# Expert routing of an early-fusion transformer block: one scan for the prefix sums, one indicator product on ScalarE, expert weights loaded in two halves, four dummy matrix products instead of eight

## The chip, the core and the metric

The kernel runs on one NeuronCore of a Trainium2 chip. A core has a matrix engine (TensorE, in the profile PE for its products and PEld for its weight loads), a vector engine (VectorE, DVE), an activation engine (ScalarE, ACT), a general engine (GpSimd, POOL) and a queue that only issues transfers (SyncE, SP). They run side by side and meet at semaphores. Data lies in an on-chip memory of 128 partitions (SBUF), products land in eight banks of a second one (PSUM), and 16 DMA engines move data to and from the device's main memory. The metric is the time of one execution in microseconds. All data is fp32, but for a few exact small integers in bf16.

## The reference

Four images of 256 tokens and 32 text tokens each go through a tokenizer with two layers of linear attention, a talking-heads attention, a multi-head attention with a mixture of 8 experts (two experts for each token), a joint attention, and a second mixture of 8 experts (one for each token). The change touches the two mixtures only. What they compute, cut to the core:

```python
# first mixture: t is (1152, 192); w1 (8, 768, 192), w2 (8, 192, 768)
logits = t @ gate_w.T + gate_b
top_val, top_idx = jax.lax.top_k(logits, 2)
score = jax.nn.softmax(top_val, axis=-1)
cw = zeros((T, 8)).at[arange(T)[:, None], top_idx].add(score)
for e in range(8):
    he = gelu(t @ w1[e].T + b1[e])
    out = out + cw[:, e:e+1] * (he @ w2[e].T + b2[e])
# second mixture: the same with the one likeliest expert, silu, gate = max(softmax(x @ Wg))
```

## The kernel before, in words

Tokens are held as 12 tiles of 96 partitions (`TT = 12`, `CP = 96`). Both mixtures, `s = 0` and `s = 1`, work in this way. VectorE finds the experts of each token. `route(s)` then sorts the token-expert pairs by expert: pairs of one expert are laid out in tiles ("slots") of 128, and there are 26 slots for the first mixture and 16 for the second. To do so it needs, for every group of 96 pairs (`r` groups: 24 or 12), how many pairs of each expert lie before it.

- TensorE makes two products of the one-hot table `ohr` (lines 781 and 782): with the triangle `tri` the count of earlier pairs within a group, with `ones` the totals of each group.
- VectorE copies both (L1527) and forms the prefix over the groups by doubling steps, five for 24 groups and four for 12, each a copy (L1534) and an addition (L1535). From the last prefix it gets the number of slots of each expert (L1540 to L1546) and with it the expert of each slot, `eid` (L1550 to L1553). Then follow the place of each pair (L1558 to L1563), its slot (L1569 to L1571), its lane within the slot (L1572), an indicator `one` of the slot (L1574), two products of that indicator with the partition number (L1576) and with the group number (L1577), and an indicator of the lane, `place_of` (L1579, 96 x 3072 elements for the first mixture).
- TensorE multiplies the two indicators (L792, one product for each group), which gives the pair that lies in each lane of each slot. VectorE copies the result (L1583) and turns it into row numbers, `slot_row` (L1587 to L1592).
- GpSimd gathers the rows of two slots at a time from the table `tokens` in main memory (L1903). TensorE turns them (L804, L805), VectorE evacuates them (L1614 for `s = 0`, L1617 for `s = 1`), and the loop `two_tiles` starts with the products of L814 (`all_rows`) and L824, followed by the second layer in L851. VectorE copies the first-layer weights of each slot's expert to a fixed place (L1600).

Where TensorE would wait, it makes dummy products of ones, `idle_products(n)` at L415: n products of 128 x 512, each shown as two instructions in the profile. In `mixture(s)` there are five while VectorE routes, and after the product of the indicators 8 for `s = 0` and 3 for `s = 1`. They stand in program order ahead of L804.

SP issues all loads. In the first mixture it waits until the last attention projection has been added, then issues the first-layer weights of all 8 experts (`load_w1`, L1988, 4.6 MB, six transfers), then the two copies of the tokens into the table `tokens` (L2014) and the last four second-layer weights (L1994). The weights lie in columns 0 to 9215 of the buffer `big`. In the multi-head attention before it the same columns hold the turned attention weights, in three buffers `PT` of 5184 columns, of which half a batch element takes one, in turn. The last four second-layer weights and a gather use the same 16 DMA engines; a gather waits for `tokens` and `slot_row`.

Of the kernel before, what the change touches and what calls it, by code (L numbers as in the profile page):

```python
# [12 lines left out]
ACT = mybir.ActivationFunctionType  # L13
# [4 lines left out]
B = 4  # L18
# [57 lines left out]
W1_LOADS = 6  # L76
# [24 lines left out]
def build(nc, a, out):  # L101
    with ExitStack() as ctx:
# [25 lines left out]
        def low_part(n):  # L128
# [40 lines left out]
              for i in range(3)]  # L169
# [67 lines left out]
            .rearrange("p (a n) -> p a n", a=3)  # L237
        tiles_of = sb("tiles_of", [CP, EX])
# [98 lines left out]
        zeros_ready = sem("zeros_ready")  # L337
        spare_zeroed = sem("spare_zeroed")
# [28 lines left out]
        def output_step(u):  # L367

            b, x = divmod(u - (BT + 3), CK * BT)
            if b >= 0 and x < NT + 2 and x != NT:  # L370
                return HG * b, min(x, NT)
            b, x = divmod(u - (CK * BT + 3), CK * BT)
            if b >= 0 and x < 2 * NT + 4:
                G, x = divmod(x, NT + 2)
                if x != NT:
                    return HG * b + 1 + G, min(x, NT)
            return 0, None

# [11 lines left out]
        def _(pe):  # L390
# [385 lines left out]
            def mixture(s):  # L776
# [4 lines left out]
                pe.matmul(ps[0:CP, 0:r * EX], tri, ohr[:, 0:r, :], start=True, stop=True)  # L781
# [6 lines left out]
                pe.wait_ge(in_slots, s + 1)  # L788
                ps = claim(("slots", s), "dve")
# [5 lines left out]
                idle_products((8, 3)[s])  # L795
# [188 lines left out]
        def _(act):  # L984
# [155 lines left out]

            def mixture(s, func):
# [25 lines left out]
            for k in range(CK):  # L1167
                ps = take(("wqk", k))
                act.activation(wqkv96[2][:, k, 0:C], ps[0:CP, 0:C], ACT.Copy).then_inc(act_evac, 1)
            mixture(0, ACT.Gelu)  # L1170
# [36 lines left out]
            evac96(11, batches=[1, 2, 3])  # L1207
            act.wait_ge(gate_e, 2)
# [5 lines left out]
        def _(dve):  # L1214
# [156 lines left out]
            dve.tensor_scalar(lanes[:, :], consts[:, K_LO:K_LO + 128], 128.0, None, ALU.add)  # L1371
            dve.wait_ge(spare_zeroed, 4)
# [143 lines left out]
            def route(s):  # L1516
# [10 lines left out]
                dve.tensor_copy(cnt[:, :, 0:r, :], ps[0:CP, 0:2 * r * EX]  # L1527
                                .rearrange("p (a g e) -> p a g e", a=2, g=r)).then_inc(dve_evac, 1)
# [10 lines left out]
                c3 = cmp[:, 0:EX * NB].rearrange("p (e k) -> p e k", e=EX)  # L1539
                link(dve.tensor_tensor(c3, old[:, r - 1, :].unsqueeze(2).to_broadcast([CP, EX, NB]),  # L1540
                                       consts[:, K_128:K_128 + NB].unsqueeze(1).to_broadcast([CP, EX, NB]),
                                       ALU.is_gt))
# [15 lines left out]
                link(dve.tensor_tensor(new[:, 0:r, :], old[:, 0:r, :], cnt[:, 1, 0:r, :], ALU.subtract))  # L1558
                link(dve.tensor_tensor(new[:, 0:r, :], new[:, 0:r, :], cnt[:, 0, 0:r, :], ALU.add))
# [7 lines left out]
                one = one_tile[:, 0:r * n].rearrange("p (g n) -> p g n", g=r)  # L1567
                of_token = in_tile[:, 0:2 * r * n].rearrange("p (g a n) -> p g a n", g=r, a=2)
# [5 lines left out]
                link(dve.tensor_tensor(one, consts[:, K_S:K_S + n].unsqueeze(1).to_broadcast([CP, r, n]),  # L1574
                                       tile.unsqueeze(2).to_broadcast([CP, r, n]), ALU.is_equal))
                dve.tensor_scalar(of_token[:, :, 0, :], one, consts[:, K_P1:K_P1 + 1], None, ALU.mult)  # L1576
                dve.tensor_tensor(of_token[:, :, 1, :], one,  # L1577
# [3 lines left out]
                    .then_inc(in_slots, 1)  # L1581
                ps = take(("slots", s))
# [12 lines left out]
            def add_experts(s, weights_of_tokens):  # L1595
# [7 lines left out]
                dve.wait_ge(ld_w1[s], 16 * W1_LOADS)  # L1603
# [192 lines left out]
        def _(pool):  # L1796
# [6 lines left out]

            zeros = z[0:64, 0:2, :].rearrange("p i c -> p (i c)")
# [137 lines left out]
        def _(sp):  # L1942
# [39 lines left out]
            def load_w1(s):  # L1982
                for at, dims, first in W1_PARTS:
                    for k in range(CK):
                        lo, hi = max(dims[0], CP * k), min(dims[1], CP * k + CP)
                        if lo < hi:
                            r = at[0] + lo - dims[0]
                            sp.dma_start(w1all[r:r + hi - lo, :, at[1]:at[1] + F // 2],  # L1988
                                         a["ew1"][s, :, lo - CP * k:hi - CP * k, k, first:first + F // 2]
# [10 lines left out]
            for s in range(2):  # L2000
                if s == 0:

                    sp.wait_ge(dve_evac, free_at[("proj", R_P1, B - 1, NT - 1)])
                    load_w1(0)
                    sp.wait_ge(ln_y, B * 8 + B)
                else:

                    sp.wait_ge(gathered[0][0], 16 * CHOICES[0])
                    load_w1(1)
# [118 lines left out]
```

## Time and profile before

| what | value |
|---|---|
| median of 3 runs | 1015.14 us (1014.59 to 1017.35) |
| the profiled execution, its own time | 1015.7 us |
| its span, first to last instruction | 1013.8 us |
| granted TensorE clock over the span | 0.946 |
| PE busy | 933.2 us, 92% |
| DVE busy | 525.4 us, 52% |
| ACT busy | 424.9 us, 42% |
| POOL busy | 258.5 us, 25% |

"Busy" is the time in which an engine executes. "Idle" time of an engine that no one waits for costs nothing. The chain of waits is followed back from the last instruction to what released it, and its shares tell which engine sets the time where. A granted clock of 1.00 is 2.4 GHz and 0.50 is 1.2 GHz. The two routings lie at about 686 to 703 us and 911 to 922 us, the loops over the slots behind them.

### The profile page before, as it was taken

What the parts mean: (1) busy time and instruction counts of PE and PEld (TensorE: products, weight loads), DVE (VectorE), ACT (ScalarE), POOL (GpSimd) and SP (SyncE); (2) the same over time, 40 slices, a digit from 0 to 9 for tenths busy, and PEclk for the clock granted to TensorE, in tenths of its full rate; (3) what the DMA queues carried; (4) which work ended last, traced back from release to release, by engine and by line L of the source; (5) the groups of instructions that cost most, each with busy time, mean ns of one, the idle gap of its engine ahead of it and who ended that gap; (6) DMA issues with size and microseconds to landing.
All of it is one profiled execution on the core that took longest, in us unless ns stands there. A gap on an engine that the chain in (4) does not pass through costs nothing.

```text
span 1013.8 us, 21092 instructions
## 1 busy us (share of the span) xinstructions
PE 933.2 (92%) x7346; PEld 744.0 (73%) x7347; DVE 525.4 (52%) x1676; ACT 424.9 (42%) x1148; POOL 258.5 (25%) x392
## 2 busy tenths in 40 slices
PE   7699799869999999999799999987999998988996
PEld 3359668747888888888576666574899985775996
DVE  0386576584444644546426666567344337466333
ACT  0253464422554454545116666520445542431552
POOL 1100100151332332322023333210454422012431
PEclk9898998979999999999989999986999999988998
DMA  9800000020000000000000000039111119033113
GB/s 351 274 1 1 1 0 1 1 95 0 2 2 2 2 2 2 2 2 2 2 1 1 2 1 2 2 79 281 39 46 43 41 49 225 10 120 130 43 40 86
DMA packets 28060, 50.27 MB, mean 50 GB/s; under 512 B 4476, under 2 KB 21804, under 8 KB 27084
## 3 DMA queue, kind: packets, MB, share of 16 engines
q1 hardware_dynamic: 23756, 40.55, 13.6%
q0 software_dynamic: 4224, 8.66, 2.7%
q8 instruction: 50, 0.82, 0.3%
q14 instruction: 30, 0.25, 0.1%
HBM read 41.13 MB, written 8.06 MB: 49 GB/s over the span
## 4 chain that ended last, share of the span: by engine, by line
PE 81%; DVE 14%; issue 2%; ACT 1%; DMA 1%; POOL 0%; ACTq 0%; DVEq 0%; SPq 0%; POOLq 0%
PE bank L599 12%; PE bank L851 9%; PE bank L608 7%; PE bank L682 6%; PE bank L814 6%; PE bank L617 4%; PE bank L692 3%; PE bank L567 3%; PE bank L824 3%; PE bank L424 3%; PE bank L708 2%; PE bank L415 2%; DVE st L1231 2%; PE bank L458 2%; PE bank L484 2%
## 5 line engine op out<-in xcount | busy, mean ns | idle before, releaser
L599 PE MATMUL bank<-low,qg 96*120 96x288 f32 x464 | 133.4, 410 | 0.5 <-DVE low L1352 0.5
L1819 POOL TENSOR_TENSOR rstd<-ve,mhalf 96x3 f32<-96x3 f32 (+1 forms) x44 | 35.2, 800 | 303.4 <-DVE ve L1237 303.4
L1855 POOL TENSOR_TENSOR qg<-low,wlT 96x240 f32<-96x240 f32 x116 | 68.8, 595 | 161.3 <-PE bank L599 143.7
L1397 DVE TENSOR_REDUCE nm<-bank 120x1 f32<-120x288 f32 x116 | 53.1, 458 | 109.7 <-PE bank L599 108.2
L1065 ACT ACTIVATE pt<-bank,nm 120x288 f32<-120x288 f32 x116 | 58.1, 501 | 108.4 <-DVE nm L1397 107.9
L608 PEld LDWEIGHTS bank<-wms,pt 121*96 121x96 f32 x696 | 84.9, 162 | 16.6 <-issue 0.6
L608 PE MATMUL bank<-wms,pt 121*96 121x120 f32 x696 | 90.1, 265 | 0.4 <-ACT big L1076 0.4
L599 PEld LDWEIGHTS bank<-low,qg 96*120 96x120 f32 x464 | 76.6, 183 | 18.0 <-issue 2.1
L851 PE MATMUL bank<-low,big 128*128 x504 | 87.7, 329 | 0.9 <-ACT big L1151 0.9
L851 PEld LDWEIGHTS bank<-low,big 128*128 128x128 f32 x504 | 81.6, 189 | 4.4 <-issue 4.4
L682 PE MATMUL bank<-low,qg 96*126 96x288 f32 x224 | 75.8, 421 | 0.9 <-DVE low L1352 0.9
L1903 POOL DMA_INDIRECT big<-tokens,slot_row x42 | 46.3, 1102 | 114.7 <-PE bank L805 62.9
L1134 ACT ACTIVATE yT<-bank,nm 126x288 f32<-126x288 f32 x112 | 55.7, 500 | 46.1 <-DVE nm L1486 46.0
L1151 ACT ACT_TABLE_LOAD x21 | 26.9, 1283 | 106.6 <-PE bank L824 106.6
L1486 DVE TENSOR_REDUCE nm<-bank 126x1 f32<-126x288 f32 x112 | 50.4, 453 | 40.1 <-PE bank L682 40.0
L1887 POOL TENSOR_TENSOR qg<-low,hmask 96x126 f32<-96x126 f32 x112 | 43.9, 393 | 94.4 <-PE bank L682 94.2
L1151 ACT ACTIVATE big<-bank,low 128x128 f32<-128x128 f32 x252 | 67.4, 400 | 0.3
L1600 DVE COPY low<-big 128x1152 f32 x42 | 31.9, 761 | 67.2 <-PE bank L814 64.0
L814 PE MATMUL bank<-big,low 128*128 128x128 f32 x504 | 65.4, 279 | 0.6 <-DVE big L1614 0.6
L814 PEld LDWEIGHTS bank<-big,low 128*128 128x128 f32 x504 | 60.4, 191 | 3.4 <-DVE big L1614 0.8
L692 PEld LDWEIGHTS bank<-ident,yT 126*96 126x96 f32 x336 | 39.5, 126 | 21.4 <-ACT yT L1134 3.7
L692 PE MATMUL bank<-ident,yT 126*96 126x126 f32 x336 | 54.1, 269 | 0.4 <-ACT yT L1134 0.3
(246 smaller groups left out, 1702.6 us busy)
## 6 DMA issues: line engine op xcount, KB each, us to landing
low<-in_ew SPq DMA_DIRECT2D x16, 579.0 KB, 7.3
big<-in_patches SPq DMA_DIRECT2D x7, 1024.0 KB, 13.2
big<-in_ew SPq DMA_DIRECT2D x4, 1152.0 KB, 13.5
big<-in_ew SPq DMA_DIRECT2D x4, 768.0 KB, 20.4
tokens<-y SPq DMA_DIRECT2D x3, 864.0 KB, 17.9
z<-results SPq DMA_DIRECT2D x8, 216.0 KB, 4.0
low<-in_qkv_w SPq DMA_DIRECT2D x2, 768.0 KB, 10.8
big<-in_ew SPq DMA_DIRECT2D x4, 384.0 KB, 11.8
```

Of the source, the lines that this page charges most:

```text
L599: mm = pe.matmul(bank[v % 3][0:MR, 0:N], qg[v % 4][0:r, k, :], kT[0:r, k, N * b:N * b + N], start=(k == 0), stop=(k == CK - 1))
L608: mm = pe.matmul(bank[3 + v % 2][0:CP, MR * c:MR * c + MR], pt[v % 4][:, CP * c:CP * c + CP], wms[v % 4][:, :], start=True, stop=True)
L682: pe.matmul(bank[u % 3][0:HC * n, 0:N], qb[u % 4][:, 0:HC * n], kT[0:CP, o, N * b:N * b + N], start=True, stop=True).then_inc(mh_s, 1)
L692: mm = pe.transpose(bank[3 + u % 3][0:CP, HC * n * c:HC * n * (c + 1)], P_rows[u % 4][0:HC * n, CP * c:CP * c + CP], ident[0:HC * n, 0:HC ...
L814: mm = pe.matmul(half[p][q][:, f, :], w1s[p][:, 128 * (HH * q + f):128 * (HH * q + f) + 128], xsT[p][:, 1 - q, :], start=(first and f == 0 ...
L851: mm = pe.matmul(bank[6 + p][:, 0:C], hidS[p][:, f, :], w2all[:, bass.ds(e, 1), C * f:C * f + C], start=(f == 0), stop=(f == FC - 1))
L1065: act.activation(pt[v % 4][0:MR, :], bank[v % 3][0:MR, 0:N], ACT.Exp, bias=nm[v % 4][0:MR, :], accum_out=sums[v % 4][0:MR, :]).then_inc(tk ...
L1134: act.activation(P_rows[u % 4][0:HC * n, :], bank[u % 3][0:HC * n, 0:N], ACT.Exp, bias=nm[u % 4][0:HC * n, :]).then_inc(mh_exp, 1)
L1151: ins = act.activation(hidS[p][:, f, :], bank[2 + 2 * p + q][:, 128 * (f % HH):128 * (f % HH) + 128], func, bias=w2all[:, bass.ds(e, 1), F ...
L1397: dve.tensor_reduce(nm[v % 4][0:MR, :], bank[v % 3][0:MR, 0:N], AX.X, ALU.max, negate=True)\
L1486: dve.tensor_reduce(nm[u % 4][0:HC * n, :], bank[u % 3][0:HC * n, 0:N], AX.X, ALU.max, negate=True).then_inc(mh_max, 1)
L1855: pool.tensor_tensor(qg[u][0:CP, :, :].rearrange("p k (h n) -> p k h n", h=H), qT[0:CP, :, n0:n0 + RT].unsqueeze(2).to_broadcast([CP, CK, ...
```

## The change

Five edits, all around the two routings:

1. The five (four) doubling steps become one scan over all experts and groups, with a table `not_first` that is 0 at the first group of each expert and 1 elsewhere, so that the sum restarts there. The triangle product takes `tri - 1` (`tri_less`), so that it gives the count within the group less the group's total; one addition then gives the exclusive prefix. The two tables are made at the start of the kernel.
2. `eid` is computed after `place_of` instead of before the places.
3. The product with the partition number is made by ScalarE (`tile_places`), the one with the group number stays on VectorE. TensorE waits for both.
4. `load_w1(0)` is split: experts 0 to 3 are loaded once the outputs of the third batch element of the multi-head attention are made, experts 4 to 7 once those of the fourth are. The three `PT` buffers are renumbered so that the one that lies over the first four experts isn't used for the last batch element.
5. After the product of the indicators of the first mixture there are 4 dummy products instead of 8.

```diff
         PT = [big[0:CP, NT * HC * N * i:NT * HC * N * (i + 1)].rearrange("p (c h n) -> p c h n", c=NT, h=HC)
-              for i in range(3)]
+              for i in (1, 2, 0)]
...
-                pe.matmul(ps[0:CP, 0:r * EX], tri, ohr[:, 0:r, :], start=True, stop=True)
+                pe.wait_ge(route_consts, 1)
+                pe.matmul(ps[0:CP, 0:r * EX], tri_less[:, :], ohr[:, 0:r, :], start=True, stop=True)
...
                 pe.wait_ge(in_slots, s + 1)
+                pe.wait_ge(of_slots, s + 1)
...
-                idle_products((8, 3)[s])
+                idle_products((4, 3)[s])
...
+            def tile_places(s):
+                act.wait_ge(tile_known, s + 1)
+                act.activation(of_token(s)[:, :, 0, :], one_of_tile(s), ACT.Identity,
+                               scale=consts[:, K_P1:K_P1 + 1]).then_inc(of_slots, 1)
...
+            dve.wait_ge(scan_ones, 1)
+            for s in range(2):
+                dve.memset(not_first[s][:, :, 0:1], 0.0)
+            dve.tensor_scalar(tri_less[:, :], tri, -1.0, None, ALU.add).then_inc(route_consts, 1)
...
-                old, new = cnt[:, 1, :, :], scan[0]
-                d, n = 1, 0
-                while d < r:
-                    dve.tensor_copy(new[:, 0:d, :], old[:, 0:d, :])
-                    link(dve.tensor_tensor(new[:, d:r, :], old[:, d:r, :], old[:, 0:r - d, :], ALU.add))
-                    n += 1
-                    old, new, d = new, scan[n % 2], 2 * d
+                link(dve.tensor_copy(totals.rearrange("p (e g) -> p e g", e=EX),
+                                     ps[0:CP, r * EX:2 * r * EX].rearrange("p (g e) -> p e g", g=r)))
+                link(dve.tensor_tensor_scan(before.rearrange("p e g -> p (e g)"),
+                                            not_first[s].rearrange("p e g -> p (e g)"), totals, 0.0, ALU.mult, ALU.add))
...
+                dve.tensor_tensor(new[:, 0:r, :], before.rearrange("p e g -> p g e"),
+                                  ps[0:CP, 0:r * EX].rearrange("p (g e) -> p g e", g=r), ALU.add).then_inc(dve_evac, 1)
...
-                    sp.wait_ge(dve_evac, free_at[("proj", R_P1, B - 1, NT - 1)])
-                    load_w1(0)
+                    sp.wait_ge(mh_o, HG * (B - 1))
+                    load_w1(0, 0, EX // 2)
+                    sp.wait_ge(mh_o, HG * B)
+                    load_w1(0, EX // 2, EX)
                     sp.wait_ge(ln_y, B * 8 + B)
```

VectorE in the first `route`, from the copy of the counts to the place of a pair, before. The scan's buffers are parts of `big`:

```order
L1527 COPY big<-bank 96x384
L1534 COPY big<-big 96x8
L1535 TENSOR_TENSOR big<-big 96x184
L1534 COPY big<-big 96x16
L1535 TENSOR_TENSOR big<-big 96x176
L1534 COPY big<-big 96x32
L1535 TENSOR_TENSOR big<-big 96x160
L1534 COPY big<-big 96x64
L1535 TENSOR_TENSOR big<-big 96x128
L1534 COPY big<-big 96x128
L1535 TENSOR_TENSOR big<-big 96x64
L1540 TENSOR_TENSOR big<-big,consts 96x72
```

and now:

```order
L1558 COPY big<-bank 96x192
L1560 SCALAR_TENSOR_TENSOR big<-not_first,big 96x192
L1564 TENSOR_TENSOR big<-big,consts 96x72
L1566 TENSOR_TENSOR big<-big,bank 96x192
L1569 TENSOR_REDUCE tiles_of<-big 96x8
L1571 TENSOR_TENSOR big<-tiles_of,consts 96x64
```

The eleven instructions of copy and doubling have become a copy and a scan (printed as SCALAR_TENSOR_TENSOR at line 1560), an addition that reads the bank stands beside the comparison, and the three instructions of `eid` are gone from here.

VectorE again, at the end of that `route`, before:

```order
L1574 TENSOR_TENSOR big<-consts,big 96x624
L1576 TENSOR_SCALAR big<-big,consts 96x24x26
L1577 TENSOR_TENSOR big<-big,consts 96x24x26
L1579 TENSOR_TENSOR low<-lanes,lane 96x3072
L1583 COPY big<-bank 128x52
```

and now:

```order
L1588 TENSOR_TENSOR big<-consts,big 96x624
L1591 TENSOR_TENSOR big<-big,consts 96x24x26
L1593 TENSOR_TENSOR low<-lanes,lane 96x3072
L1598 TENSOR_TENSOR big<-end_of,consts 1x208
L1600 TENSOR_REDUCE eidf<-big 1x26
L1601 TENSOR_SCALAR eid<-eidf 1x26
L1604 COPY big<-bank 128x52
```

The product of L1576 has left VectorE, and `eid` stands behind `place_of`, ahead of the copy of the slots.

SP's queue from the first-layer weights to the store of the tokens, before (the last entry of a row tells what it waits for):

```order
L1988 DMA big<-in_ew 32x8x384 [waits dve_evac]
L1988 DMA big<-in_ew 96x8x384 x2
L1988 DMA big<-in_ew 32x8x384
L1988 DMA big<-in_ew 64x8x384 x2
L2014 DMA tokens<-y 96x12x192 [waits ln_y]
```

and now:

```order
L2011 DMA big<-in_ew 32x4x384 [waits mh_o]
L2011 DMA big<-in_ew 96x4x384 x2
L2011 DMA big<-in_ew 32x4x384
L2011 DMA big<-in_ew 64x4x384 x2
L2011 DMA big<-in_ew 32x4x384 [waits mh_o]
L2011 DMA big<-in_ew 96x4x384 x2
L2011 DMA big<-in_ew 32x4x384
L2011 DMA big<-in_ew 64x4x384 x2
L2039 DMA tokens<-y 96x12x192 [waits ln_y]
```

The six weight transfers of 8 experts have become twice six of 4 experts, released by `mh_o` (the outputs of the multi-head attention) in place of `dve_evac` (the projection).

## Rows read from the trace of the kernel before

**Rows 1.** Chain of waits, 686 to 933 us: start us, us, engine, what it wrote.

```profile
701.41 1.22 PE bank L792 x24
702.64 9.29 PE bank L415 x16
...
712.96 0.94 PE bank L814 x6
...
924.41 2.71 DMA big<-tokens,slot_row
```

**Rows 2.** Timeline of VectorE in the first route: start us, us, instruction, [idle before].

```profile
688.30 0.55 DVE L1527 COPY big<-bank 96x384 f32<-96x384 f32 x1 [0.42 <-PE bank L782]
...
691.05 0.23 DVE L1540 TENSOR_TENSOR big<-big,consts 96x72 f32<-96x72 f32 x1
...
692.07 0.36 DVE L1550 TENSOR_TENSOR big<-end_of,consts 1x208 f32<-1x208 f32 x1
...
692.95 0.15 DVE L1555 TENSOR_TENSOR start_of<-end_of,tiles_of 96x8 f32<-96x8 f32 x1
...
693.33 0.35 DVE L1558 TENSOR_TENSOR big<-big 96x192 f32<-96x192 f32 x1
...
696.83 0.54 DVE L1576 TENSOR_SCALAR big<-big,consts 96x624 bf16<-96x624 f32 x1
```

**Rows 3.** Timeline of the other engines beside it and of the copy of the slots.

```profile
688.94 0.49 ACT L1165 ACTIVATE yT<-bank 96x384 f32<-96x384 f32 x1 [2.42 <-PE bank L765]
...
692.79 4.84 PE L415 MATMUL bank<-ones 128*128 128x512 f32 x10
...
702.67 0.21 DVE L1583 COPY big<-bank 128x52 f32<-128x52 f32 x1 [1.32 <-PE bank L792]
...
705.80 1.09 POOL L1903 DMA_INDIRECT big<-tokens,slot_row  x1 [0.30 <-issue]
```

**Rows 4.** Transfers from 706 to 707 us: issue, size, us to landing.

```profile
big<-tokens,slot_row POOLq DMA_INDIRECT x1, 4.8
```

**Rows 5.** Timeline of the second route.

```profile
912.05 6.17 PE L415 MATMUL bank<-ones 128*128 128x512 f32 x10
912.29 0.35 DVE L1527 COPY big<-bank 96x192 f32<-96x192 f32 x1 [1.05 <-PE bank L782]
...
914.05 0.23 DVE L1540 TENSOR_TENSOR big<-big,consts 96x72 f32<-96x72 f32 x1
...
921.00 0.47 PE L792 MATMUL bank<-big,low 96*128 96x32 bf16 x12 [2.79 <-DVE low L1579]
...
921.50 0.19 DVE L1583 COPY big<-bank 128x32 f32<-128x32 f32 x1 [0.56 <-PE bank L792]
...
927.47 0.91 PE L814 MATMUL bank<-big,low 128*128 128x128 f32 x6
```

**Rows 6.** Stretches: us, busy (instructions) of PE, granted clock, DMA share, GB/s.

```profile
680.00:690.00 10.00, 7.34 (x41) 0.50 1.09 224
700.00:701.00 1.00, 0.00 (x0) 0.69 1.09 372
707.00:708.00 1.00, 1.00 (x4) 0.89 1.01 404
922.00:923.00 1.00, 1.00 (x2) 0.63 0.00 0
926.00:927.00 1.00, 0.35 (x2) 1.00 0.36 98
```

**Rows 7.** Chain of waits in the multi-head attention's last two batch elements.

```profile
635.48 0.62 PE bank L708 x8
...
658.00 1.64 PE bank L708 x24
```

**Rows 8.** Chain of waits around the projections' normalisation.

```profile
668.22 0.89 DVE st L1231 x3
...
674.44 0.89 DVE st L1231 x3
```

More of the change, by code:

```diff
@@ L237, in build @@
             .rearrange("p (a n) -> p a n", a=3)
+        tri_less = sb("tri_less", [CP, CP])
+        not_first = [sb(f"not_first{i}", [CP, EX, TT * CHOICES[i]]) for i in range(2)]
         tiles_of = sb("tiles_of", [CP, EX])
@@ L337, in build @@
         zeros_ready = sem("zeros_ready")
+        scan_ones = sem("scan_ones")
+        route_consts = sem("route_consts")
+        tile_known = sem("tile_known")
+        of_slots = sem("of_slots")
         spare_zeroed = sem("spare_zeroed")
@@ L377, in output_step, with one_of_tile, of_token @@
             return 0, None
+        def one_of_tile(s):
+            return one_tile[:, 0:TT * CHOICES[s] * SLOTS[s]].rearrange("p (g n) -> p g n", n=SLOTS[s])
+        def of_token(s):
+            r, n = TT * CHOICES[s], SLOTS[s]
+            return in_tile[:, 0:2 * r * n].rearrange("p (g a n) -> p g a n", g=r, a=2)
         block = ctx.enter_context(nc.Block())
@@ L1546, in route @@
                 link(dve.tensor_reduce(end_of[:, :], c3, AX.X, ALU.add))
-                n = SLOTS[s]
+                link(dve.tensor_tensor(start_of[:, :], end_of[:, :], tiles_of[:, :], ALU.subtract))
+                link(dve.tensor_scalar(start_of[:, :], start_of[:, :], 128.0, None, ALU.mult))
+                link(dve.tensor_tensor(new[:, 0:r, :], new[:, 0:r, :],
+                                       start_of[:, :].unsqueeze(1).to_broadcast([CP, r, EX]), ALU.add))
+                link(dve.tensor_tensor(new[:, 0:r, :], new[:, 0:r, :], ohr[:, 0:r, :], ALU.mult))
+                link(dve.tensor_reduce(posf[:, 0:r], new[:, 0:r, :], AX.X, ALU.add))
+                n = SLOTS[s]
+                by_128, raised, tile = small[:, 0, 0:r], small[:, 1, 0:r], small[:, 2, 0:r]
+                link(dve.tensor_scalar(by_128, posf[:, 0:r], -63.5, 1.0 / 128, ALU.add, ALU.mult))
+                link(dve.tensor_scalar(raised, by_128, WHOLE, None, ALU.add))
+                link(dve.tensor_scalar(tile, raised, -WHOLE, None, ALU.add))
+                dve.scalar_tensor_tensor(out=lane16[:, 0:r], in0=tile, scalar=-128.0, in1=posf[:, 0:r],
+                                         op0=ALU.mult, op1=ALU.add)
+                dve.tensor_tensor(one_of_tile(s), consts[:, K_S:K_S + n].unsqueeze(1).to_broadcast([CP, r, n]),
+                                  tile.unsqueeze(2).to_broadcast([CP, r, n]), ALU.is_equal).then_inc(tile_known, 1)
+                dve.wait_ge(tile_known, s + 1)
+                dve.tensor_tensor(of_token(s)[:, :, 1, :], one_of_tile(s),
+                                  consts[:, K_ROW:K_ROW + r].unsqueeze(2).to_broadcast([CP, r, n]), ALU.mult)
+                dve.tensor_tensor(place_of[:, 0:r, :], lanes[:, :].unsqueeze(1).to_broadcast([CP, r, 128]),
+                                  lane16[:, 0:r].unsqueeze(2).to_broadcast([CP, r, 128]), ALU.is_equal)\
+                    .then_inc(in_slots, 1)
                 c3 = cmp[0:1, 0:n * EX].rearrange("p (s e) -> p s e", e=EX)
@@ L1802, in _ @@
             pool.wait_ge(consts_ready, 1)
+            pool.memset(not_first[0][:, :, :], 1.0)
+            pool.memset(not_first[1][:, :, :], 1.0).then_inc(scan_ones, 1)
             zeros = z[0:64, 0:2, :].rearrange("p i c -> p (i c)")
@@ L1981, in _, with load_w1 @@
             sp.dma_start(wproj[:, :, :], a["wproj"][0]).then_inc(ld_fused, 16)
-            def load_w1(s):
+            def load_w1(s, e0, e1):
                 for at, dims, first in W1_PARTS:
@@ L2008, in _ @@
                     sp.wait_ge(gathered[0][0], 16 * CHOICES[0])
-                    load_w1(1)
+                    load_w1(1, 0, EX)
                     sp.wait_ge(dve_evac, free_at[("a", TT - 1)])
```

47 lines of the change are left out of this document (12 added, 35 removed).

## Prediction

> **What bounds the kernel.** By the busy times TensorE is the bound, with 92% of the span. So a saving on VectorE counts only where TensorE waits for it. I read the chain of waits in order of time first, and it shows such a place ahead of each mixture [rows 1]: TensorE starts L792 at 701.41, when VectorE's `place_of` is done, and then, behind the dummy products of L415 (9.29 us), the loop's first product L814 at 712.96. From there on the loop is TensorE's own. Then the timelines, for the steps in front of L792 [rows 2, 5] and the engines beside them [rows 3]; the view of the transfers, for the landing of a gather [rows 4]; busy time and granted clock by stretches [rows 6]; and the chain again, for the time at which the attention's outputs are made and for the same step with and without transfers beside it [rows 7, 8]. What L814's start moves by, the end moves by, unless the loop itself runs at another clock.
>
> **First route, VectorE up to `in_slots`** [rows 2]. Before: L1527 starts at 688.30, `place_of` ends at about 701.36 (TensorE follows at 701.41 [rows 1]), 13.06 us.
> - The copy shrinks from 96x384 (0.55) to 96x192, which took 0.35 in the second route [rows 5]: -0.20.
> - From the end of L1527 (688.89 with its gap) to L1540 (691.05) are 2.16 us of doubling steps. One scan over 96x192 comes in. No row shows a scan. From below, an elementwise step over 96x192 took 0.35 (L1558); from above, twice the elements took 0.55 (L1527). I take the middle, 0.45, plus a gap of 0.04: -1.67.
> - L1540 takes 0.26 to the next start, L1558 and its twin L1559 0.39 each, 1.04 together. Now one addition of that size remains and the comparison runs into it unlinked (about 0.15): 0.55, so -0.49.
> - `eid`, 692.07 to 692.95, goes behind `place_of`: -0.88.
> - L1576 (0.54, of which 0.08 lies under the next step, that doesn't wait for it) goes to ScalarE: -0.46. The ScalarE step covers 624 elements; 384 took it 0.49 [rows 3], so 0.5 to 1.0. Behind L1576's end (697.37) VectorE works 4.0 us more until `place_of` is done, which covers it; without this cover it would cost its 1.0.
> Sum -3.70: `in_slots` comes at 697.66 in the old time scale. TensorE's five dummy products of that stretch end at 697.63 [rows 3], so it doesn't hold this back. A shorter scan would win nothing beyond that point.
>
> The Trainium skill has a rule that speaks against the scan: by "DVE: opcode table, instruction layouts, handler registers and perf-mode slots", section "Datapath and trigger behaviour", the built-in tensor_tensor_scan runs at half throughput. By it the scan would take the upper end, and the sum of both routes would be about 0.15 us less; by the elementwise row it would be 0.15 more. No run before this one shows it.
>
> **First slots and gather.** TensorE no longer pauses from 697.63 to 701.41, in which pause the clock fell to 1.2 GHz [rows 6]. So L792's 24 products run at 2.4 GHz: 12 of them took 0.47 in the second mixture at that clock [rows 5, 6], so 0.94 in place of 1.22. `eid` (0.93 with its gap) runs beside them and ends at 698.59. The copy L1583 then starts at 698.70 in place of 702.67: -3.97. From there to the issue of the second gather are 3.13 us [rows 3], so 701.83. Before, the gathers landed slowly: the one issued at 705.80 took 4.8 us [rows 4], while the DMA engines were fully taken by weights and tokens (share 1.09 at 700) [rows 6]. In the second mixture, with the queues empty, it took 2.7, and L814 followed 0.35 after the landing (924.41 + 2.71 to 927.47) [rows 1, 5].
>
> **The weights moved.** The first half of `load_w1(0)` starts when the third batch element's outputs end (636.1), the second after the last ones (659.6) [rows 7]; before, the load waited for the projections behind them. Each is 2.4 MB. At the 224 GB/s that such a load reached from 680 to 690 [rows 6] they take 11 us each, to about 649 and 673, before the tokens can be stored (their normalisation ends behind 674.4 [rows 8]). So tokens and last weights meet empty queues, and the gathers should land in 2.7. SP issues six transfers more, with nobody behind it. The loads then run beside the attention. I take 0 for that: three steps of the normalisation took 0.89 us at 668.2 without transfers and 0.89 at 674.4 with the weights coming in [rows 8]. If TensorE's reads suffered 2% in 22 us it would be 0.4 us.
>
> **Four dummy products fewer.** Eight ended at 711.93 and covered the landing at 710.6. Eight instructions at 0.427 at full clock after 698.65 end at 702.1. The second gather lands at 704.5, L814 starts at 704.9: -8.06 against 712.96. With eight products and the rest of the change it would be 705.9, so this edit alone is worth 1.0, and it opens a pause.
>
> **Second route** [rows 5]. From 192 elements in 0.35 and 384 in 0.55 follows about 0.15 and 0.1 for each 96 elements, so 0.25 for a step of this route with its 96. Copy 0.35 to 0.25, -0.10; doubling 1.41 (912.64 to 914.05) against 0.34 for a scan with its gap, -1.07; comparison and additions 0.84 to 0.45, -0.39; `eid` with a third fewer elements, -0.71; L1576 with 192 elements for 624, -0.24. Sum -2.51, to 918.44, just behind TensorE's dummy products (918.22). `eid` (0.8) now lasts longer than L792 (0.47), so the copy comes at 919.28 against 921.50: -2.22, and all after it follows.
>
> **What the clock takes.** Twice before, TensorE had nothing to do for 2.8 us or more, and the clock fell: at 700.4 in the pause from 697.63, and at 922.4 after that from 918.22 [rows 6]. Both times the low stretch lay over dummy products and cost little. Now the pauses move right in front of the loops. In the first mixture: products until 702.1, four turning products at 703.1, then nothing until 704.5, 2.2 us in all. In the second: the three dummy products run at full clock and end at 921.6 in place of 925.8, the second gather lands at 924.9, 3 us. So I expect 1.2 GHz in the first iteration of both loops, where TensorE is the bound and half of each low microsecond is lost. The low stretch ended before 926 in the second and at 707.1 in the first [rows 6], so it lasted about 3.5 and 6.8 us; with 5 as the middle each loop loses 2.5. Nothing excludes 0, nor 3.4 each.
>
> **Constants.** Two memsets and a 96x96 step on VectorE and two memsets on GpSimd at the start, under 1 us, while TensorE makes the projections of the first attention from finished data: 0, or 0.5 if that cover fails.
>
> **Sum.** -8.06 - 2.22 + 5.0 = -5.3. The profiled execution took 1015.7 (span 1013.8 and 1.9 around it), so 1010.4. The median of the runs shown is 0.5 lower, 1015.14, so I predict 1010.0.
>
> **Rivals.**
> - The clock stays at 2.4 GHz in both loops: -10.3, 1005. For: the second mixture's wait at 926 (1.3 us) didn't lower it [rows 6]. Against: both longer pauses did. 15%.
> - The early load doesn't free the queues, or the gathers take 4.8 us for another reason (as first in their queue): the first mixture gains 2.1 less, 1012.2. Against it stands only the one pair in the second mixture. 8%.
> - Slower: once low, the clock stays low in the loops, because the products of a tile pair wait for VectorE's and ScalarE's evacuations in between. From 680 to 690 it stayed at 1.2 GHz through a stretch with 7.34 us of products in 10 [rows 6]. Each microsecond costs 0.5, so the gain of 10.3 is gone at 20.6 us of low clock in both loops together; at 28, 1019. Against: after 707 and 926, with TensorE busy, it came back and stayed. 5%.
> - The forecast, clock low for 3 to 7 us in one loop or both: 72%, 1006.5 to 1012.5.
>
> **Range and chances.** 1005.0 to 1013.3 takes in the first rival and leaves out the slow one. 0.3% is 3.0 us, about what can be told from no change: between 1012.1 and 1018.2 lies all of the slow end of the forecast (8%), most of the second rival (5%) and part of the third (2%): same 0.15. Slower 0.05. Faster 0.80.
>
> **What would show it.** In the changed profile: a scan of 0.35 to 0.55; L792 of the first mixture about 3.7 us earlier after its counts and without a pause of TensorE in front; weight transfers at 636 and 660 and none issued at 674; gathers landing in 2.7 in both mixtures; L814 18.2 us after TensorE's counting products (26.3 before); a granted clock of 0.5 in the first 3 to 7 us of each loop. The prediction is wrong if the clock stays up, if the gathers land in over 4, or if the attention's steps grow while the weights load.

## The result, and the profile after

The changed kernel takes 1005.25 us (median of 4 runs, 1003.08 to 1006.19) against 1014.92 us for the kernel before in the same series; the ratio is 0.9897, with a 95% interval of 0.9873 to 0.9920. Two later series of it gave 0.9888 (0.9867 to 0.9909) and 0.9920 (0.9898 to 0.9942). So it is 8 to 11 us faster, where the prediction said 5 (1010.0), about half of it; its first rival, 1005, is what came.

The page of the changed kernel, the busy times (us, share, instructions), answers to the small table shown of before:

```profile
span 1004.1 us, 21069 instructions
...
PE 927.4 (92%) x7338; PEld 741.6 (74%) x7339; DVE 521.7 (52%) x1659; ACT 426.5 (42%) x1150; POOL 259.1 (26%) x394
```

The totals say little: TensorE and VectorE are less busy by 5.8 and 3.7 us, and the span is shorter by 9.7. The timeline of the first route and of the start of its loop in the changed kernel says where (start us, us, instruction, idle before it and who ended that):

```profile
688.02 0.35 DVE L1558 COPY big<-bank 96x192 f32<-96x192 f32 x1 [0.42 <-PE bank L798]
688.40 0.55 DVE L1560 TENSOR_TENSOR_SCAN big<-not_first,big 96x192 f32<-96x192 f32 x1
...
689.14 0.60 DVE L1566 TENSOR_TENSOR big<-big,bank 96x192 f32<-96x192 f32 x1
...
692.50 4.84 PE L430 MATMUL bank<-ones 128*128 128x512 f32 x10
...
693.66 0.82 ACT L1160 ACTIVATE big<-big,consts 96x624 bf16<-96x624 f32 x1 [0.59 <-DVE big L1588]
...
697.79 0.80 PE L809 MATMUL bank<-big,low 96*128 96x52 bf16 x24 [0.45 <-DVE low L1593]
...
698.43 3.68 PE L430 MATMUL bank<-ones 128*128 128x512 f32 x8
...
698.62 0.21 DVE L1604 COPY big<-bank 128x52 f32<-128x52 f32 x1
...
701.76 1.09 POOL L1926 DMA_INDIRECT big<-tokens,slot_row  x1 [0.31 <-issue]
703.26 0.30 PE L821 MATMUL bank<-ident,big 128*128 128x128 f32 x1 [1.15 <-DMA big<-tokens,slot_row]
...
704.46 0.33 PE L821 MATMUL bank<-ident,big 128*128 128x128 f32 x1 [0.79 <-DMA big<-tokens,slot_row]
...
704.77 0.91 PE L831 MATMUL bank<-big,low 128*128 128x128 f32 x6
...
705.61 1.61 PE L841 MATMUL bank<-big,low 64*128 64x128 f32 x24
```

The reader should see three things. TensorE's pause in front of the product of the indicators (L809) is 0.45 us, where it lasted from 697.63 to 701.41 [rows 1, 3]. The copy of the slots (L1604) starts at 698.62, where it was 702.67. And the loop's first product (L831, before L814) starts at 704.77, where it was 712.96 [rows 1].

The timeline of the second route and of the start of its loop:

```profile
905.03 0.35 DVE L1560 TENSOR_TENSOR_SCAN big<-not_first,big 96x96 f32<-96x96 f32 x1
...
911.40 2.82 PE L430 MATMUL bank<-ones 128*128 128x512 f32 x6
...
911.66 0.17 DVE L1604 COPY big<-bank 128x32 f32<-128x32 f32 x1
...
917.34 0.33 PE L821 MATMUL bank<-ident,big 128*128 128x128 f32 x1 [1.01 <-DMA big<-tokens,slot_row]
...
917.64 0.91 PE L831 MATMUL bank<-big,low 128*128 128x128 f32 x6
...
918.48 2.90 PE L841 MATMUL bank<-big,low 64*128 64x128 f32 x24
```

The stretches at the start of both loops in the changed kernel (stretch, its length, busy time and instructions of PE, granted clock, share of the DMA engines, GB/s):

```profile
702.00:703.00 1.00, 0.11 (x1) 1.00 0.35 98
703.00:704.00 1.00, 0.41 (x2) 1.00 0.32 97
704.00:705.00 1.00, 0.54 (x4) 1.00 0.03 10
705.00:706.00 1.00, 1.00 (x12) 1.00 0.29 98
...
917.00:918.00 1.00, 0.66 (x5) 1.00 0.00 0
918.00:919.00 1.00, 1.00 (x9) 0.77 0.41 115
...
921.00:922.00 1.00, 1.00 (x7) 0.52 0.00 0
922.00:923.00 1.00, 1.00 (x11) 1.00 0.00 0
```

At the first loop the clock stayed at 2.4 GHz (1.00) through the wait. At the second it fell to 1.2 GHz between 918 and 919 and was back at 922, and L841's 24 products took 2.90 us; in the first loop they took 1.61.

The weights are issued from 635.88 and all have been issued at 662.7, then the tokens at 677.58 (SP's queue in the changed kernel):

```profile
635.88 26.83 SPq L2011 DMA_DIRECT2D big<-in_ew  x12
677.58 2.67 SPq L2039 DMA_DIRECT2D tokens<-y  x2
```

Cut at four points, the two profiled executions compare like this (us; the counting products are L781 before and L797 now, the last second-layer product is the last start of L851 or L868):

| stretch | before | changed | difference |
|---|---|---|---|
| start to the first counting products | 686.7 | 686.4 | -0.3 |
| first counting to the last second-layer product | 142.5 | 134.6 | -7.9 |
| to the second counting products | 82.1 | 82.7 | +0.6 |
| second counting to its last second-layer product | 88.0 | 86.9 | -1.1 |
| to the end | 14.5 | 13.5 | -1.0 |

The code of the stretches with -0.3, +0.6 and -1.0 is not part of the change. They differ by where the granted clock is low. The first varies between executions of one kernel, and the last two go together with what the clock did at the two loops, as the next section shows.

### The profile page after: what moved, and what is told of

The parts are those of the page before. It is cut to its first block, busy times and chain, and to the rows that moved or that the text cites. A ratio compares the mean times of both kernels' runs of the same rounds, so it can differ in the third digit from the quotient of the medians.

```text
span 1004.1 us, 21069 instructions
## 1 busy us (share of the span) xinstructions
PE 927.4 (92%) x7338; PEld 741.6 (74%) x7339; DVE 521.7 (52%) x1659; ACT 426.5 (42%) x1150; POOL 259.1 (26%) x394
## 3 DMA queue, kind: packets, MB, share of 16 engines
q1 hardware_dynamic: 23852, 40.55, 13.7%
## 4 chain that ended last, share of the span: by engine, by line
PE 80%; DVE 13%; issue 3%; DMA 2%; ACT 1%; POOL 0%; SPq 0%; DVEq 0%; POOLq 0%; ACTq 0%
PE bank L614 12%; PE bank L868 8%; PE bank L623 7%; PE bank L697 6%; PE bank L831 6%; PE bank L632 4%; PE bank L707 4%; PE bank L582 3%; PE bank L841 3%; PE bank L439 2%; PE bank L723 2%; PE bank L499 2%; PE bank L473 2%; DVE st L1255 2%; PE bank L537 2%
## 5 line engine op out<-in xcount | busy, mean ns | idle before, releaser
L868 PE MATMUL bank<-low,big 128*128 x504 | 87.6, 329 | 0.7 <-ACT big L1173 0.7
L868 PEld LDWEIGHTS bank<-low,big 128*128 128x128 f32 x504 | 81.6, 189 | 3.9 <-issue 3.9
L831 PE MATMUL bank<-big,low 128*128 128x128 f32 x504 | 65.7, 280 | 0.0
L831 PEld LDWEIGHTS bank<-big,low 128*128 128x128 f32 x504 | 60.7, 192 | 2.8 <-issue 0.2
## 6 DMA issues: line engine op xcount, KB each, us to landing
big<-in_patches SPq DMA_DIRECT2D x7, 1024.0 KB, 13.7
big<-in_ew SPq DMA_DIRECT2D x2, 1152.0 KB, 14.7
```

The source lines that it names most:

```text
L831: mm = pe.matmul(half[p][q][:, f, :], w1s[p][:, 128 * (HH * q + f):128 * (HH * q + f) + 128], xsT[p][:, 1 - q, :], start=(first and f == 0 ...
L868: mm = pe.matmul(bank[6 + p][:, 0:C], hidS[p][:, f, :], w2all[:, bass.ds(e, 1), C * f:C * f + C], start=(f == 0), stop=(f == FC - 1))
```

## The experiments

Every variant ran in turn with the kernel before. The totals of one kernel's executions scatter by 3 to 9 us, more than most single edits bring. So the stretch from the counting products to the last second-layer product in each profile is the finer measure. The table also has what lies behind each mixture, and whether the granted clock fell to 1.2 GHz at the start of the first and of the second loop (a fall over the dummy products alone, as in the kernel before, is not counted):

| kernel | counting products start | first mixture: to L814's product / to L851's / stretch | between the mixtures | second mixture: stretch | to the end | clock falls at loop 1 / 2 | ratio to before (95%) |
|---|---|---|---|---|---|---|---|
| before | 686.7 | 26.3 / 31.3 / 142.5 | 82.1 | 88.0 | 14.5 | no / no | 1 |
| edit 4 alone | 684.0 | 26.2 / 31.3 / 142.5 | 82.1 | 87.9 | 14.8 | no / no | 1.0001 (0.9989 to 1.0013) |
| edit 5 alone | 686.2 | 25.1 / 32.7 / 143.8 | 80.4 | 88.0 | 14.3 | yes / no | 0.9978 (0.9963 to 0.9993) |
| edits 1 to 3 alone | 690.5 | 24.4 / 31.8 / 142.9 | 80.4 | 86.7 | 13.5 | yes / yes | 0.9994 (0.9981 to 1.0006) |
| all but edit 4 | 683.6 | 24.5 / 32.4 / 143.4 | 83.8 | 85.7 | 14.5 | yes / no | 0.9979 (0.9965 to 0.9994) |
| all but edit 5 | 690.1 | 20.8 / 25.9 / 137.1 | 82.7 | 86.9 | 13.7 | no / yes | 0.9939 (0.9916 to 0.9961) |
| changed, first profile | 686.4 | 18.4 / 23.4 / 134.6 | 82.7 | 86.9 | 13.5 | no / yes | 0.9897 (0.9873 to 0.9920) |
| changed, second profile | 683.7 | 18.5 / 23.5 / 134.7 | 82.0 | 86.0 | 14.4 | no / no | 0.9888 (0.9867 to 0.9909) |
| changed, third profile | 683.7 | 18.4 / 23.5 / 134.7 | 82.0 | 85.9 | 14.8 | no / no | 0.9920 (0.9898 to 0.9942) |
| changed, dummies 1 and 1 | 683.9 | 18.8 / 26.0 / 137.0 | 80.5 | 87.2 | 13.6 | yes / yes | 0.9924 (0.9898 to 0.9950) |
| changed, dummies 2 and 2 | 684.3 | 18.7 / 26.0 / 137.1 | 80.4 | 86.8 | 13.6 | yes / yes | 0.9930 (0.9907 to 0.9952) |
| changed, dummies 4 and 6 | 690.5 | 19.1 / 25.6 / 136.6 | 80.5 | 85.9 | 16.0 | yes / no | 0.9916 (0.9894 to 0.9938) |
| changed, dummies 6 and 6 | 689.7 | 19.1 / 24.1 / 135.3 | 84.4 | 86.0 | 15.0 | no / no | 0.9920 (0.9890 to 0.9950) |
| the same again | 684.0 | 18.5 / 23.5 / 134.7 | 82.0 | 85.8 | 14.3 | no / no | 0.9924 (0.9902 to 0.9946) |

The table shows what a fall of the clock costs in its mixture and what it costs in the whole execution, and the two are not the same. Compare the first mixture with and without a fall: 137.0 and 137.1 us against 134.7. But between the mixtures five of the six profiles with a fall have 80.4 to 80.5 us, and the eight without one 82.0 to 84.4 (all but edit 4, the sixth, has 83.8). The second mixture, with the shorter route, takes 86.7 to 87.2 us with a fall and 85.7 to 86.0 without, and the end is 13.5 to 13.7 us in all five profiles with one and 14.3 to 16.0 in the nine without. The end shows how. These are the stretches from 4 us behind the last start of L868 on, in the first profile of the changed kernel (fall at the second loop) and then in its second (none):

```profile
994.60:996.60 2.00, 1.98 (x13) 1.00 0.78 215
996.60:998.60 2.00, 0.00 (x0) 0.61 0.78 210
```

```profile
990.40:992.40 2.00, 2.00 (x10) 0.64 0.76 222
992.40:994.40 2.00, 1.22 (x4) 0.50 0.81 216
```

In the first the clock falls when TensorE has finished, in the second while 14 instructions are still to be done. Why the later fall moves is not shown. So the whole execution has to be compared: from the first counting products to the end, the profiles with (1, 1) and (2, 2), in which the clock fell at both loops, took 318.3 and 317.9 us, and the second and third of the changed kernel, in which it fell at neither, 317.1 and 317.4. Falls at both loops together cost 0.5 to 1.2 us there.

### The changed kernel again, twice

No edit. Theory A says the clock falls only after a long pause and rarely at the first loop; rival B, that the first profile was lucky there.

> The changed kernel once more, to see how far the granted clock differs between executions. Theory A (the pauses in front of the loops lower the clock only where they leave TensorE without work for long; first mixture 2.0 us of pause in pieces, second 2.9): low clock at the second loop in most executions, at the first in few, each costing 1.2 to 1.7 us; median 1004 to 1006. Rival B (the clock falls at both loops in most executions and the profiled one was lucky): this profile shows a granted clock of 0.5 in the first loop too, and the median lies 1 to 2 us higher, 1006 to 1007.

> The changed kernel a third time, beside its variants with other numbers of dummy products. Theory A: from the counting products to the last second-layer product 134.6 to 134.7 us in the first mixture, and 86.0 (clock stays up) or 86.9 (it falls) in the second. Time 1002 to 1006; what differs between its executions lies before the first counting products, which come at 684, 686.5 or 690 us.

Medians 1004.04 and 1003.96. In both profiles the clock stayed at 2.4 GHz at both loops. So over three profiles of this kernel it fell at the first loop in none and at the second in one, at a cost of 0.9 to 1.0 us in the mixture (86.9 against 85.9 and 86.0). Rival B falls. Theory A missed too: it had expected a fall at the second loop in most executions, for 1.2 to 1.7 us. Three variants have the same three dummy products there and the same shorter route (all but edit 4, all but edit 5, edits 1 to 3 alone); counted with the three of the changed kernel, it fell in three of six profiles.

### More and fewer dummy products

```diff
-                idle_products((4, 3)[s])
+                idle_products((1, 1)[s])    # and (2, 2), (6, 6), (4, 6)
```

> One dummy product in place of 4 and 3 after the product of the indicators, so the pauses in front of the loops grow by 2.6 us (to about 4.6) and 1.7 us (to about 4.6). The first product of each loop starts at the same time, as the second gather sets it. Theory A: the clock now falls at both loops, which costs 1.2 to 2.5 us at each, so 2 to 4 us slower than the changed kernel (1007 to 1009). Rival C (what the clock does in front of the loops hardly matters, since the loops hide it): within 1 us of the changed kernel.

> Two dummy products at both places, pauses of about 3.7 and 3.7 us in pieces. Theory A: the clock falls at both loops in most executions; first mixture 136 to 137 us, second 86.5 to 87.2; 1.5 to 3 us slower than the changed kernel. If the clock is up at both: 134.7 and 86.0, and the pause in the changed kernel is far from the point at which it falls.

> Six dummy products in place of 4 and of 3. They end at about 703.7 and 916.7, before the second gather lands (704.4 and 917.3), so the first product of each loop starts as before. Theory A: no fall of the clock in front of either loop, 1 to 2 us faster than the changed kernel (1003 to 1004). Rival C: no difference. Rival D (the products delay the turning of the first gather): 0.3 to 0.6 us slower at each loop's start.

> Six dummy products at both places once more. If the late start of the first counting products (690 us) in its first profile was chance, this one may show 684 or 686.5, and the median falls to 1003 to 1006. If it belongs to this kernel, its median is again near 1008 and its profile shows about 690.

> Six dummy products in place of three in the second mixture, the first left as changed (4). Theory A: no fall of the clock at the second loop, 86.0 us from its counting products to its last second-layer product, so 0 to 0.9 us faster than the changed kernel, too little to be sure of. Rival C (the clock in front of the loop costs nothing): no difference in that stretch either, where the changed kernel shows 86.9.

With one dummy product the turning products wait 3.62 us in one piece, and the clock falls at the first loop. Stretches of the kernel with (1, 1):

```profile
700.00:701.00 1.00, 0.34 (x2) 1.00 0.06 18
701.00:707.00 6.00, 4.88 (x34) 0.50 0.19 53
707.00:708.00 1.00, 1.00 (x7) 0.58 0.00 0
708.00:709.00 1.00, 1.00 (x11) 1.00 0.00 0
```

From L814's product to L851's are 7.2 us in place of 5.0, and the mixture takes 137.0 us in place of 134.7: a fall costs 2.3 us in the mixture. With (2, 2) the wait is 2.83 us, and the fall costs 2.4. So within the first mixture the prediction had the price of a fall about right (2.5); it was wrong that four dummy products leave a pause that brings one, and most of the price is given back behind the mixture. The medians are 1005.67 for (1, 1) and 1005.25 for (2, 2), beside 1004.04 and 1003.96 for the changed kernel in the same series: 1.6 and 1.3 us, where 2 to 4 and 1.5 to 3 were expected. So rival C, that a fall hardly matters, is wrong for the mixtures and nearly right for the total. With (6, 6) neither loop starts at a low clock in either profile, and nothing is lost at the loop's start: rival D falls. Against the changed kernel it wins nothing in the first mixture (135.3 at a late start, 134.7) and, where the clock falls in the changed kernel, 0.9 in the second. That can't be told in the total: 1004.66 in the second series, beside 1003.96 for the changed kernel. The series before gave 1008.09, with three of six executions over 1010. The kernel with (4, 6) was to save 0 to 0.9 us; the second mixture shows 85.9, but the median is 1004.32, and in its profile the clock fell at the first loop (136.6), where the code is that of the changed kernel:

```profile
707.93 0.31 PE L821 MATMUL bank<-ident,big 128*128 128x128 f32 x1 [1.14 <-DMA big<-tokens,slot_row]
...
710.69 2.90 PE L841 MATMUL bank<-big,low 64*128 64x128 f32 x24
```

The waits are 1.14 and 0.90 us there, about those of the changed kernel, and L841 took 2.90 us in place of 1.61. So a fall at the first loop with four dummy products does occur, and "none in three" is not "never".

### All but edit 5

```diff
-                idle_products((4, 3)[s])
+                idle_products((8, 3)[s])
```

> The changed kernel with 8 dummy products in the first mixture, as before. By the prediction's working they end at 698.4 plus 6.8, at 705.2, so the first product of the loop starts 0.9 to 1.0 us later than with four, and the clock stays up. So 0 to 1 us slower than the changed kernel if the clock stays up there with four as well (1005 to 1006.3), 0.5 us faster if it falls there in most executions.

This profile starts late, and in every profile with a start near 690 the dummy products in front of L809 end later, so that L809 starts 12.0 us after the counts in place of 11.4. Beside the one of (4, 6), which starts late as well, the loop's first product comes 1.7 us later (20.8 against 19.1), where 0.9 to 1.0 was expected. The prediction had let the loop start 0.4 us behind the end of the eight dummy products. In this profile, as before the change (711.93 to 712.96 [rows 1]), it is 1.0 us, as the turning products and VectorE's evacuation stand in between. The clock stayed up at the first loop and fell at the second. The total differs by more: the median is 1009.31, and none of seven executions is under 1007. The profiled one, 1012.28, is one with the late start. The others lie at 1007.1 to 1013.0, at least 3 us above the changed kernel's 1004; 1.7 of that is explained, and the rest stays open.

### Edit 4 alone, and all but edit 4

```diff
-                    sp.wait_ge(mh_o, HG * (B - 1))
-                    load_w1(0, 0, EX // 2)
-                    sp.wait_ge(mh_o, HG * B)
-                    load_w1(0, EX // 2, EX)
+                    sp.wait_ge(dve_evac, free_at[("proj", R_P1, B - 1, NT - 1)])
+                    load_w1(0, 0, EX)
```

(with the old order of the buffers; and the reverse of it put into the kernel before.)

> The kernel before with edit 4 alone (weights in two halves, earlier). Theory E (the early load empties the queues, but by itself uncovers nothing): the second gather lands 2.7 us after its issue in place of 4.8, and the first product of the first loop still waits for the eight dummy products: 26.3 us from the start of the counting products to it, as before, 0 us in the total. The attention's steps beside the weights keep their durations. Rival F (the transfers disturb the attention or its instruction supply): the multi-head attention's stage is over 0.3 us longer.

> The changed kernel with the first mixture's weights loaded as before (edit 4 undone). Slots are known 4 us earlier, but the store of the tokens lands at 703.3 of the old time scale (its second copy took 17.9 us from 685.4), and the gathers wait for it and for the queues: second gather lands at about 709.6 to 710.6, so the first product of the loop comes 23.3 to 24.3 us after the counting products, 5 to 6 us later than in the changed kernel (18.4). If the early load were worth nothing: 18.4.

Edit 4 alone wins nothing. The gathers do land in 2.7 us, at 705.8, but the eight dummy products run until 709.2 in this execution. Taken away from the changed kernel it loses all of the first mixture's gain (143.4 us against 142.5 before), and the total is 0.9979 of that before. The timeline of that kernel:

```profile
701.20 1.12 POOL L1926 DMA_INDIRECT big<-tokens,slot_row  x1 [27.38 <-DMA tokens<-y]
...
706.61 0.45 PE L821 MATMUL bank<-ident,big 128*128 128x128 f32 x1 [7.23 <-DMA big<-tokens,slot_row]
...
708.10 1.65 PE L831 MATMUL bank<-big,low 128*128 128x128 f32 x6 [0.40 <-DVE big L1635]
```

The first gather is released by the store of the tokens and no longer by `slot_row`, and TensorE waits 7.23 us. The loop's first product comes 6.1 us later than in the changed kernel (24.5 against 18.4). I had expected 5 to 6. What I had not expected is that the clock falls in that wait. The stretches show it:

```profile
703.00:704.00 1.00, 0.00 (x0) 1.00 0.99 408
704.00:705.00 1.00, 0.00 (x0) 0.58 1.01 403
705.00:710.00 5.00, 2.99 (x12) 0.50 0.16 49
710.00:714.00 4.00, 4.00 (x31) 0.50 0.08 25
714.00:715.00 1.00, 1.00 (x9) 0.80 0.00 0
```

The loop starts at half clock and loses 2.9 us in its first iteration (7.9 from L814's product to L851's in place of 5.0), so that this kernel's first mixture is 0.9 us longer than before, with a route that is 3.2 us shorter.

### Edit 5 alone, and edits 1 to 3 alone

```diff
-                idle_products((8, 3)[s])
+                idle_products((4, 3)[s])
```

(The same in the kernel before. Edits 1 to 3 alone are the changed kernel with eight dummy products and with the load put back as above.)

> The kernel before with edit 5 alone (4 dummy products for 8 in the first mixture). The dummy products would end near 708.5, but the second gather lands at 710.6, since the queues are full. So the first product of the loop at 711.0, 24.3 us after the counting products in place of 26.3: 2 us won, unless the clock falls in the pause.

> Edits 1 to 3 alone: late weights, eight dummy products. As with late weights and four dummy products: 23.3 to 24.3 us from the counting products to the loop, since the dummy products end at about 705.5, before the second gather lands. The second mixture as in the changed kernel, 13.9 us. In the total 4 to 5 us less than before.

Both make the loop's first product earlier, by 1.2 and 1.9 us, and in both the clock falls in the wait for the gather. Then L851 comes 1.4 and 0.5 us later than before. Of edit 5 alone I had expected 2.0 us at the loop's first product. In the total it does win, 0.9978 with an interval that leaves out 1, although its first mixture is 1.3 us longer: between the mixtures it has 80.4 us for 82.1. The 4 to 5 us that I expected of edits 1 to 3 are not there: 0.9994, no change. The expectation of edits 1 to 3 had left the clock out, and that of edit 5 named it only as an exception. The second mixture keeps its gain with edits 1 to 3 (86.7).

In the second route of edit 5 alone the clock stayed at 2.4 GHz although TensorE waited in one piece:

```profile
920.15 0.47 PE L792 MATMUL bank<-big,low 96*128 96x32 bf16 x12 [2.60 <-DVE low L1579]
```

## Why the prediction was wrong, step by step

- **First route.** -3.70 was predicted up to `in_slots`, and the counts-to-slots time went from 14.7 to 11.4, -3.3. The copy took 0.35 as said. The scan took 0.55 in place of the 0.45 taken. By the Trainium skill, "DVE: opcode table, instruction layouts, handler registers and perf-mode slots", section "Datapath and trigger behaviour", it runs at half throughput; the trace agrees, with 0.55 for 192 elements and 0.35 for 96, where an elementwise step over 192 took 0.35 [rows 2]. The addition that reads the bank took 0.60, where 0.40 had been taken for it; it overlaps the comparison before it by 0.08 only, and why it is longer than the 0.35 of the other additions of that size is not shown. ScalarE's product took 0.82 us beside VectorE's own work of 4.0, inside the bounds of 0.5 to 1.0.
- **Slots and gather.** The copy of the slots was predicted 3.97 earlier and is 4.05 earlier, of which 0.3 is the earlier start of the whole; L809 took 0.80 in place of the 0.94 worked out. The second gather's issue (701.83 predicted, 701.76), the landing in 2.7 and the loop's first product (704.9, 704.77) came as worked out. By the distance from the counting products, 18.2 was said and 18.4 is there.
- **The weights moved.** Loaded from 636, with the attention's times unchanged: the counting products start at 684.0 with edit 4 alone and at 686.4 in the changed kernel, against 686.7. The nearest pair is all but edit 4, which loads late, and the changed kernel's later profiles, which load early: 683.6 and 683.7. Rival F, the disturbed attention, has nothing for it. Nor has the prediction's second rival, as the gathers landed in 2.7 us, or its third, as the clock was back within 4 us of its fall at the second loop of the changed kernel, and within about 10 us in every variant.
- **The four dummy products.** The prediction gave this edit 1.0 us. The profiles show 1.7, between two with the same late start; the 0.4 us between the last of eight dummy products and the loop were too few, as said above.
- **Second route.** -2.22 predicted, -2.3 measured (16.2 to 13.9).
- **What the clock takes** is the step that failed. It put +2.5 us on each mixture, 5.0 in all. In the mixtures of the changed kernel, 0 was measured in the first, in all three profiles, and 0.9 to 1.0 in the second, in one of three: 0.3 on average. Three things were wrong in it. The falls were taken as certain: the rows of before showed them behind pauses in one piece of 3.8 and 2.8 us, while those of the changed kernel are 1.9 us in two pieces (1.15 and 0.79), with turning products between, and 2.7 in two pieces (1.70 and 1.01), and I treated the sums as one. That the pieces are the reason is my reading and not shown: the clock also fell once with pieces of 1.14 and 0.90, and stayed once with 2.60 in one piece. Then the price at the second loop was taken from the whole low stretch; it came to 0.9 where it fell. And the price was taken inside the mixture alone, with nothing for what lies behind: in the two variants in which the clock fell at both loops, this cost 0.5 to 1.2 us of the execution and not 5.0.

Without that step the sum of the prediction is -10.3 and the time 1004.9, against 1005.25. That was the first rival, with 15%; it should have had the larger chance, or the clock terms a weight of their own in the sum, each by its probability. That the two agree to 0.4 us is in part luck: in the first profile the two mixtures are 9.0 us shorter, with the fall at the second loop in it, and 0.7 us comes from stretches outside the change.

What else differs is outside the change. In all profiles the counting products of the first mixture start at about 684, 686.5 or 690 us, whichever kernel it is: the kernel before at 686.7, with edit 4 alone at 684.0, the changed one at 686.4 and twice at 683.7, and four variants at about 690. In the profile of (6, 6) that starts late, the page by stretches shows where, against the changed kernel below it:

```profile
485.00:488.00 3.00, 1.44 (x35) 0.89 0.00 0
488.00:491.00 3.00, 2.21 (x55) 0.50 0.00 0
...
497.00:500.00 3.00, 2.90 (x30) 0.50 0.00 0
500.00:503.00 3.00, 2.13 (x63) 0.83 0.03 5
```

```profile
485.00:488.00 3.00, 1.98 (x71) 1.00 0.00 0
488.00:491.00 3.00, 2.01 (x89) 1.00 0.02 5
...
497.00:500.00 3.00, 3.00 (x11) 1.00 0.00 0
500.00:503.00 3.00, 2.64 (x7) 1.00 0.00 0
```

Between the two attentions TensorE waits in short pieces, and in some executions the clock falls there and stays low for 13 us. In this one TensorE is 0.6 us behind the changed kernel's first profile in front of that stretch, and 6.2 behind it, where the dummy products start (503.57 against 497.33). At the counting products 3.3 us are left of it. None of the 16 timed executions of the changed kernel was over 1007, while three of eight with (1, 1), three of the first six with (6, 6), three of seven of all but edit 5 and one of seven with (4, 6) were over 1010. Whether that is chance or belongs to the programs isn't settled: (6, 6) had three in one series and none in the next.

## What to carry to other kernels

A shorter computation, an earlier load and fewer filler products each won nothing alone in the first mixture or made it up to 1.3 us longer, and nearly 8 us shorter together. In front of a loop several things arrive at once, and each edit only uncovers the next, so ask of a set of edits what is late when all are in, and of a single one what covers it. A pause of TensorE in front of work that it bounds has a second price, the clock. Give it to the sum weighted by how often the traces show a fall behind such a pause, and compare the whole execution before you believe the price: here a fall that cost 2.3 us in its mixture left 0.8 of it at the counting products of the next. Six filler products in place of four or three kept the clock up at both loops in both profiles, and the total doesn't show a gain from it.

## What the runs showed of the hardware

- A tensor_tensor_scan of 192 fp32 elements per partition took 0.55 us and one of 96 took 0.35, so about 0.15 us and 2.1 ns for each element; elementwise steps over 192 and 96 took 0.35 and 0.25, so half of that for each element.
- TensorE's clock in front of a loop: waits in one piece of 2.83, 3.19, 3.62 and 7.23 us were followed by 1.2 GHz in the profiles with (2, 2), edits 1 to 3 alone, (1, 1) and all but edit 4, and so were the waits of 3.78 and 2.79 in front of the indicator products before the change. One of 2.60 at that place was not. The wait of the kernel with edit 5 alone was 1.95 us, behind dummy products that had themselves run mostly at 1.2 GHz, and the clock fell there too. With waits of 1.15 and 0.8 us it stayed at 2.4 in three profiles of the changed kernel, and fell in the one of (4, 6) with the same code. In the second mixture, with 1.7 to 1.8 and 0.8 to 1.0, it fell in three profiles of six.
- A fall at the first loop made the first mixture 2.3 to 2.4 us longer in the profiles with (1, 1) and (2, 2), and the stretch behind it was 1.5 to 1.6 us shorter than without. With the shorter route, the second mixture took 86.7 to 87.2 us with a fall at its loop and 85.7 to 86.0 without, and the end 13.5 to 13.7 with it and 14.3 to 16.0 without.
- 4.6 MB of weights coming in beside the attention cost it nothing that could be measured: 683.7 us to the counting products with the early load, 683.6 with the late one.
